# The last layer's first two prologues inside attention's last turns, in one block, and the parameter chain behind the last root

## The edit

Attention and layer 3 become one block. Layer 3's tiles are allocated ahead, in places of attention's tiles that its last turns no longer use; its loads are issued in two groups in attention's SyncE stream; and tables (`POOL_LAST`, `ACT_LAST`, `PE_LAST`, `DVE_LAST`) name the attention steps behind which each engine takes a prologue step of layer 3's batches 0 and 1. Other PSUM banks serve these two batches. In the first block, parts 2 to 4 of the parameter chain move one turn later in GpSimd's table, TensorE's and VectorE's steps of it move later too, and one DMA group of attention (`nkeep` 0) goes ahead of the chain's stores.

```diff
 POOL_TURN = (
-    ("rgg", 0, 1), ("s5p", 1, 1), ("s5p", 2, 1), ("s5p", 3, 1), ("s5p", 4, 1), ("sgn", 1, 3), ...
+    ("rgg", 0, 1), ("s5p", 1, 1), ("s5p", 2, 0), ("s5p", 3, 0), ("s5p", 4, 0), ("sgn", 1, 3), ...
 PE_TURN
-    ... ("hq", 5, 0), ("f1", 7, -2), ("y2", 2, 0), ("proj", 0, 2),
-    ("hq", 6, 0), ("turn2", 0, -1), ("s5p", 0, -1), ("hq", 7, 0), ...
+    ... ("hq", 5, 0), ("f1", 7, -2), ("s5p", 0, -2), ("y2", 2, 0), ("proj", 0, 2),
+    ("hq", 6, 0), ("turn2", 0, -1), ("hq", 7, 0), ...
 DVE_TURN
-    ("x3", 0, -4), ("xw", 1, 1), ... ("x3", 1, -4), ("s5p", 0, -3), ("niv", 1, 0),
+    ("x3", 0, -4), ("s5p", 0, -4), ("xw", 1, 1), ... ("x3", 1, -4), ("niv", 1, 0),
-SP_BESIDE = ((("dup", 0, 0), ("dup", 1, 0)), (("nkeep", 0, 0), ("nkeep", 1, 0)))
+SP_BESIDE = ((("dup", 0, 0), ("dup", 1, 0), ("nkeep", 0, 0)), (("nkeep", 1, 0),))
...
-    def sync(sp, items):
+    def sync(sp, items, final=None):
         for stage, n, e in items:
+            if final and (stage, n, e) == ("gate2", 0, B - 1):
+                final.loads2(sp)
...
+                if final and (n, e) == (NG - 1, B - 1):
+                    final.loads1(sp)
...
+            if final:
+                final.pool(pool, POOL_LAST.get((stage, n, e), ()))
...
+            if final:
+                final.act(act, ACT_LAST.get((stage, n, e), ()))
...
+            if final:
+                final.pe(pe, PE_LAST.get((stage, n, e), ()))
...
+            if final:
+                final.dve(dve, DVE_LAST.get((stage, n, e), ()))
+
+    def front_free(eng):
+
+        for used, e, n in ((st_ready, B - 2, UNITS), (pv_ready, B - 2, NG * T), (qk_turned, B - 1, 2 * T), (turned, B - 1, KD), (qkv_ready, B - 1, T)):
+            eng.wait_ge(used.sem, used.at(e, n))
+        eng.wait_ge(dup_loaded.sem, dup_loaded.at(B, 0))
+
+    def odd_free(eng):
+
+        eng.wait_ge(st_ready.sem, st_ready.at(B - 1, UNITS))
+
+    def banks_free(pe, which):
+
+        for used, e, n in {"front": ((max_ready, B - 1, UNITS), (nT_ready, B - 1, NG), (v_ready, B - 1, T)), "scores": ((exp_ready, B - 1, UNITS),),
+                           "sums": ((add2_ready, B - 2, T),), "mlp": ((ou_ready, B - 1, NG), (add2_ready, B - 1, T))}[which]:
+            pe.wait_ge(used.sem, used.at(e, n))
...
+    def turn_bank(e, k):
+        return 4 + k if e >= 2 else k if e else 7 * k
+
+    def bu_bank(e):
+        return 7 if e < 2 else 6
+
+    def s5_bank(e, pair):
+        return 7 - pair if e else (2, 7)[pair]
+
+    def turn2_bank(e, k):
+        return 4 + k if e else k
+
+    def loads1(sp):
+
+        pre = "L3_cond_"
+        att.front_free(sp)
+        sp.dma_start(arena_c[:, 0:PREP3], prep3).then_inc(consts_loaded, 16)
...
+    def loads2(sp):
+
+        pre = "L3_cond_"
+        att.odd_free(sp)
...
+        sp.dma_start(w_1, io[pre + "W1"].rearrange("(k p) n -> p k n", p=P)).then_inc(mlp_loaded, 16)
+        sp.dma_start(w_2, io[pre + "W2"].rearrange("(k p) n -> p k n", p=P)).then_inc(mlp_loaded, 16)
...
+    def late(table):
+        for stage, n, e in steps(table):
+            if (stage, n, e) not in EARLY3:
+                yield stage, n, e
+
+    with nc.Block() as block:
...
+        @block.tensor
+        def _(pe):
+            att.pe(pe, turns(), last)
+            last.pe(pe, late(PE_TURN3))
...
+POOL_LAST = {
+    ("stats2", 0, B - 2): (("root", 0, 0),),
+    ("end", 0, B - 2): (("shift", 0, 0),),
+    ("stats2", 0, B - 1): (("root", 0, 1),),
+    ("end", 3, B - 2): (*(("x1", n, 0) for n in range(T)), ("root2", 0, 0), ("shift", 0, 1))}
+ACT_LAST = {
+    ("st", 39, B - 1): (("turn", 0, 0),),
+    ("f1", 3, B - 1): (("turn", 0, 1),),
+    ("f1", 7, B - 1): (("turn2", 0, 0),)}
+PE_LAST = {
+    ("f2", 3, B - 2): (("turn", 0, 0),),
+    ("f2", 4, B - 2): (("bu", 0, 0),),
+    ("f1", 0, B - 1): (("s5", 0, 0),),
+    ("f1", 2, B - 1): (("turn", 0, 1),),
+    ("f1", 4, B - 1): (("bu", 0, 1),),
+    ("f2", 7, B - 1): (("turn2", 0, 0),)}
+DVE_LAST = {
+    ("nkeep", 3, B - 1): (("stats", 0, 0), ("xn", 0, 0)),
+    ("end", 0, B - 2): (("skip", 0, 0),),
+    ("divide", 1, B - 1): (("scan", 0, 0), ("skip", 1, 0)),
+    ("hn", 0, B - 1): (("stats", 0, 1), ("xn", 0, 1)),
+    ("end", 3, B - 2): (("add", 0, 0), ("add", 1, 0), ("skip", 0, 1), ("stats2", 0, 0), ("hn", 0, 0), ("scan", 0, 1), ("skip", 1, 1))}
...
         reset_semaphores(nc, middle)
-        layer2(nc, att)
-        reset_semaphores(nc, start)
-        layer3(nc, ident, mods, skip3, arena_b, arena_c, x_res, out, psum)
+        last = last_layer(nc, io, mods, mod3, prep3, skip3, arena_b, arena_c, x_res, out, ident, psum, att, last_tiles(nc))
...
+            layers23(nc, att, last)
```

More of the change, by code:

```diff
@@ L2012, in act, with pe @@
                                ACT.Copy).then_inc(early_ready.sem, 1)
-    def pe(pe, items):
+            if final:
+                final.act(act, ACT_LAST.get((stage, n, e), ()))
+    def pe(pe, items, final=None):
         for stage, n, e in items:
@@ L2313, with x_done @@
+    def x_done(dve, e):
+        dve.wait_ge(x_ready.sem, x_ready.at(e, T))
+    return Programs(sync, pool, act, pe, dve, rest=rest, front_free=front_free, odd_free=odd_free, banks_free=banks_free, x_done=x_done)
 PE_TURN3 = (
@@ new lines, with last_tiles, tile @@
+LAST_TILES = (
+    ("skip", (P, B, 2, D)), ("xn", (P, T, D)), ("xT", (P, KD, L)), ("hn", (P, T, D)), ("hT", (P, KD, L)), ("sk", (P, T, D)),
+    ("wc", (P, L)), ("ws", (P, L)), ("v", (P, L)), ("xs", (P, L)), ("small", (P, 128)))
+def last_tiles(nc):
+    def tile(stack, name, shape):
+        return stack.enter_context(nc.sbuf_tensor("l3_" + name, list(shape), F32))
+    with ExitStack() as ctx:
+        tile(ctx, "kept", (P, 256))
+        tiles = {name: tile(ctx, name, shape) for name, shape in LAST_TILES}
+    with ExitStack() as ctx:
+        tile(ctx, "front", (P, FRONT_BYTES // 4))
+        tile(ctx, "values", (P, T, VSTEP * HEADS + BLOCK - VSTEP))
+        tiles["gu"], tiles["add2"] = tile(ctx, "gu", (P, KF, L)), tile(ctx, "add2", (P, T, D))
+    return tiles
@@ new lines, in last_layer, with sem, sig, x_tile @@
+def last_layer(nc, io, mods, mod3, prep3, skip3, arena_b, arena_c, x_res, out, ident, psum, att, tiles):
+    def sem(name):
+        return nc.alloc_semaphore("l3_" + name)
+    def sig(name, per=T, step=1):
+        return Signal(nc, "l3_" + name, per, step)
+    w_1, w_2, gate_bc = view(arena_b, 0, KD, FF), view(arena_b, KD * FF, KF, D), view(arena_b, GATE_AT, 2, B, D)
+    w_in, w_out = view(arena_c, W_IN_AT, KD, P), arena_c[:, W_OUT_AT:W_OUT_AT + D]
+    cosT, sinT, decay = arena_c[:, COS_AT:COS_AT + L], arena_c[:, SIN_AT:SIN_AT + L], arena_c[:, DECAY_AT:DECAY_AT + 1]
+    b_1, b_2 = arena_c[:, B1_AT:B1_AT + KF], arena_c[:, B2_AT:B2_AT + D]
+    scale1, shift1, scale2, shift2 = (mods[:, i, :, :] for i in range(4, 8))
+    small = Small(tiles["small"])
+    half = small(T)
+    bn, mv, var, rstd = small(T, 6), small(T, 2), small(T), small(T)
+    bn2, mv2, var2, rstd2 = small(T, 6), small(T, 2), small(T), small(T)
+    skip, xn, xT, hn, hT, sk = (tiles[name] for name in ("skip", "xn", "xT", "hn", "hT", "sk"))
+    wc, ws, v, xs, gu, add2 = (tiles[name] for name in ("wc", "ws", "v", "xs", "gu", "add2"))
+    add = view(arena_c, B1_AT + KF, T, D)
+    half_ready, consts_loaded, gates_loaded, mlp_loaded = sem("half_ready"), sem("consts_loaded"), sem("gates_loaded"), sem("mlp_loaded")
+    skip_loaded = [sem("skip0_loaded"), sem("skip_loaded")]
+    stats, rstd_ready, xn_ready, turned, xT_ready = sig("stats"), sig("rstd_ready", 1), sig("xn_ready"), sig("turned", KD), sig("xT_ready", KD)
+    shift_ready, skip_ready, bu_ready, xs_ready = sig("shift_ready", 1), sig("skip_ready", 1), sig("bu_ready", 1), sig("xs_ready", 1)
+    s5_ready, add1_ready, x1_ready = sig("s5_ready", T // 2), sig("add1_ready", T // 2), sig("x1_ready")
+    stats2, rstd2_ready, xn2_ready, turned2, hT_ready = sig("stats2"), sig("rstd2_ready", 1), sig("xn2_ready"), sig("turned2", KD), sig("hT_ready", KD)
+    f1_ready, gu_ready, f2_ready, add2_ready, y_ready, stored = (
+        sig("f1_ready", KF), sig("gu_ready", KF), sig("f2_ready"), sig("add2_ready"), sig("y_ready"), sig("stored", 1, 16))
+    dve_chain, pool_chain = Chain(nc.vector, sem("dve_step")), Chain(nc.gpsimd, sem("pool_step"))
+    def x_tile(e, t):
+        return x_res[:, (e * T + t) * D:(e * T + t + 1) * D]
+    def x_batch(e):
+        return x_res[:, e * T * D:(e + 1) * T * D].rearrange("p (t d) -> p t d", t=T)
+    def skip_row(e, i):
+        return skip[:, e, i:i + 1, :].to_broadcast([P, T, D])
+    def turn_bank(e, k):
[10 more added lines that the diff above has]
+        sp.dma_start(arena_c[:, 0:PREP3], prep3).then_inc(consts_loaded, 16)
+        sp.dma_start(arena_c[:, B2_AT:B2_AT + D], row_of(io[pre + "b2"]).to_broadcast([P, D])).then_inc(consts_loaded, 16)
+        sp.dma_start(arena_c[:, B1_AT:B1_AT + KF], io[pre + "b1_col"]).then_inc(consts_loaded, 16)
+        rows = skip3.rearrange("(a i k b) n -> a b i k n", a=1, i=2, k=KD)
```

(220 more changed lines are left out.)

216 lines of the change are left out of this document (10 added, 206 removed), and 8 rows, old and new, of tables (DVE_TURN, PE_TURN, POOL_TURN).

## The computation

```python
# layer 2, end
xn = layer_norm(x, norm2_g, norm2_b) * (1 + scale_mlp[:, None, :]) + shift_mlp[:, None, :]
mlp = jax.nn.gelu(xn @ W1, approximate=False) @ W2
x = x + gate_mlp[:, None, :] * mlp

# layer 3
y_mod = _ln(y) * (1 + scale_a[:, None]) + shift_a[:, None]
a_y = _s5(y_mod, Lam_re, Lam_im, B_re, B_im, C_re, C_im, D_diag, log_step)
y = y + gate_a[:, None] * a_y
y_norm = _ln(y) * (1 + scale_c[:, None]) + shift_c[:, None]
y_mod = y_norm * (1 + scale_ff[:, None]) + shift_ff[:, None]
h = jax.nn.gelu(y_mod @ W1 + b1)
ff_y = h @ W2 + b2
return y + gate_ff[:, None] * ff_y

# _s5: a diagonal complex recurrence over the 512 positions
Lam_bar = jnp.exp(Lam * dt)
B_bar = ((Lam_bar - 1.0) / Lam)[:, None] * Bc
Bu = jnp.einsum('bld,pd->blp', u.astype(B_bar.dtype), B_bar)
_, xs = jax.lax.associative_scan(binop, (A, Bu), axis=1)
return 2.0 * jnp.einsum('blp,dp->bld', xs, Cc).real + D_diag * u
```

## Baseline

| what | us |
|---|---|
| median of 3 runs | 2031.35 (2030.01 to 2032.34) |
| the profiled execution | 2035.37 |
| its span | 2033.6 |
| TensorE busy | 1760.4 (87%) |
| VectorE busy | 1350.7 (66%) |
| ScalarE busy | 1107.3 (54%) |
| GpSimd busy | 621.5 (31%) |

### Its profile

The page is one execution under the profiler, slowest core; times in us unless marked ns, Lnnn a source line. Parts: engine busy times, 40 slices in busy tenths (PEclk is TensorE's granted clock), DMA queues, the critical chain, the costliest instruction groups (busy, mean ns, idle before and its releaser), DMA issues. The chain is left out here.

```text
span 2033.6 us, 25679 instructions
## 1 busy us (share of the span) xinstructions
PE 1760.4 (87%) x8444; PEld 1055.6 (52%) x8463; DVE 1350.7 (66%) x2873; ACT 1107.3 (54%) x2117; POOL 621.5 (31%) x874
## 2 busy tenths in 40 slices
PE   2376677999999999578989999999999998599998
PEld 1154455667667666343435454545454435366666
DVE  5745888988886756257868686767677621675650
ACT  6534667877877653114675757575757572122221
POOL 0235655746744545410001010101010101344442
PEclk9756778999999999798999999999999999699999
DMA  9440000000000012203030303030303003100000
GB/s 374 122 142 1 18 10 19 19 1 19 14 1 14 19 29 62 54 1 62 5 68 2 68 2 67 3 67 3 65 4 65 5 6 104 42 11 21 11 21 21
DMA packets 94422, 83.57 MB, mean 41 GB/s; under 512 B 9881, under 2 KB 87842, under 8 KB 94034
## 3 DMA queue, kind: packets, MB, share of 16 engines
q1 hardware_dynamic: 94192, 81.91, 14.7%
q10 hardware_dynamic: 98, 0.03, 0.0%
HBM read 51.26 MB, written 5.09 MB: 28 GB/s over the span
## 5 line engine op out<-in xcount | busy, mean ns | idle before, releaser
L2183 DVE TENSOR_REDUCE l_small<-k_psum 128x1 f32<-128x512 f32 x512 | 329.2, 684 | 132.3 <-PE k_psum L2149 129.4
L1976 ACT ACTIVATE l_prob<-k_psum 128x512 f32<-128x512 f32 x512 | 286.4, 596 | 179.2 <-PE k_psum L2026 176.0
L1966 POOL TENSOR_TENSOR k_x_res<-k_x_res,k_arena_a 128x256 f32<-128x256 f32 x32 | 23.2, 726 | 466.9 <-DVE k_arena_a L2227 466.9
L2035 PE MATMUL k_psum<-l_prob,l_v 128*32 128x512 f32 x1024 | 138.1, 612 | 0.2
L2096 PE MATMUL k_psum<-k_arena_a,l_gu 128*128 128x256 f32 x512 | 133.8, 390 | 0.7 <-ACT l_gu L1992 0.7
L88 PE MATMUL k_psum<-l_turned_over,k_arena_a 128*128 128x512 f32 x256 | 120.4, 596 | 4.2 <-ACT l_gu L1992 4.2
L1461 PE MATMUL k_psum<-l_w_f,k_arena_b 128*128 128x256 f32 x512 | 121.9, 383 | 0.3 <-ACT k_arena_b L1274 0.3
L88 PE MATMUL k_psum<-k_arena_b,l_w_f 128*128 128x512 f32 x256 | 121.3, 601 | 0.0
L88 PE MATMUL k_psum<-l_hT,k_arena_b 128*128 128x512 f32 x256 | 115.8, 598 | 0.9 <-ACT l_hT L2432 0.9
L2486 PE MATMUL k_psum<-k_arena_b,l_gu 128*128 128x256 f32 x512 | 113.2, 379 | 1.5 <-DVE l_add L2541 1.5
L2096 PEld LDWEIGHTS k_psum<-k_arena_a,l_gu 128*128 128x128 f32 x512 | 96.8, 195 | 19.2 <-ACT l_gu L1992 1.5
(11 more groups left out here) (389 smaller groups left out, 3904.9 us busy)
## 6 DMA issues: line engine op xcount, KB each, us to landing
su_raw<-in_L_cond_wa SPq DMA_DIRECT2D x6, 1536.0 KB, 22.1
k_arena_b<-k_arena_c SPq DMA_DIRECT2D x32, 192.0 KB, 3.5
k_x_res<-in_x SPq DMA_DIRECT2D x1, 4096.0 KB, 19.5
k_arena_b<-k_arena_c SPq DMA_DIRECT2D x32, 128.0 KB, 3.2
out<-k_x_res SPq DMA_DIRECT2D x8, 512.0 KB, 2.9
l_mod_mlp<-mod SPq DMA_DIRECT2D x8, 384.0 KB, 3.6
l_qT<-k_arena_c SPq DMA_DIRECT2D x16, 192.0 KB, 3.6
l_kT<-k_arena_c SPq DMA_DIRECT2D x16, 192.0 KB, 3.3
```

The lines of the kernel that those rows point to most:

```text
L1966: pool.tensor_tensor(x_tile(e, n), x_tile(e, n), add2[:], ALU.add).then_inc(x_ready.sem, 1)
L1976: act.activation(prob[:, s % 2, j, :], psum[:, 2 + n % 2, :], ACT.Exp, scale=float(HD) ** -0.5).then_inc(exp_ready.sem, 1)
L2035: last = pe.matmul(psum[j * BLOCK:(j + 1) * BLOCK, 4, :], v[e % 2][:, kt, at:at + BLOCK], prob[:, n % 2, j, :], start=(kt == 0), stop=(kt ...
L2183: dve.tensor_reduce(mx[:, n % T, n // T:n // T + 1], psum[:, n % 2, :], AX.X, ALU.max).then_inc(max_ready.sem, 1)
```

## Expected

Two stretches of idle TensorE were taken to decide: the first block's end (20.15 us) and the opening of the last layer (30.4 us plus 1.5 us, 31.9 us). 2031.35 - 20.15 - 31.9 = 1979 us, range 1971 to 1993.

## Measured

The kernel now needs 2.3% less time.

The changed kernel takes 1985.78 us (median of 4 runs, 1980.96 to 1986.35) against 2030.68 us before (4 runs, 2029.47 to 2032.34): a ratio of 0.9772, 95% interval 0.9749 to 0.9796, 44.9 us less.

A forecast was written before the change was run, and what follows sets the result against it.

The forecast's parts named there:

- 20.15 us for the end of the first block: End of first block: TensorE idles until ScalarE scales the last batch's rows; queuing the chain behind the root saves 20.15 us.
- The check that the prediction made of the deferred work: GpSimd after the root: chain and memset run to about 853 us, before the second product needs GpSimd at 864 us.
- 39.4 us less 9 us of moved TensorE work, 30.4 us, for the seam: Attention's last product to last layer's first wide product: 39.4 us in series moves into attention; TensorE's 9 us stays, leaving 30.4.
- The 1.1 us for a group: Moved steps in attention's last turns: each of three transpose groups costs TensorE about 1.1 us, estimated from four in 1.12.
- 1.5 us for the slow first multiplies behind the gap: Last layer's start: first eight multiplies after the gap take 5.09 us against 3.60 us later, giving back 1.5 us.
- The way to 2057 us: Slower case, chance 0.03: moved chain and memset (36.7 us) stall TensorE, late loads keep the 39.4 us, 9 us paid twice.

## Looking back

### Why the prediction was right, and where it was off

The main cause of the measured outcome is that TensorE no longer waits through two serial stretches. The larger one is layer 3's opening, two prologues in series behind attention: with the one block and the early loads kept but the prologues run behind attention again, the kernel took 2015.29 us, so overlapping them is worth 29.5 us of the 44.9 us. The other is the 20.15 us for which TensorE idled at the end of the first block; that idling is gone, but a new wait took part of it back, and the stretch around it became 13.5 us shorter. With only the seam between attention and layer 3 changed the kernel gained 32.2 us, with only the parameter chain moved 8.0 us.

**The total.** Forecast were 1979 us and a range of 1971 to 1993; measured were 1985.78 us. Direction and mechanism held, and one term of the sum, the first of those below, was too large by 6.6 us.

**The step that was mis-sized: 20.15 us for the end of the first block.** The reasoning was that a reciprocal root waited in GpSimd's queue behind a parameter chain of 30 us and a memset of 6.92 us, though its input was ready, and that putting the chain behind the root frees all of TensorE's 20.15 us of waiting. The freeing was right: in the changed kernel the root follows its input within half a microsecond, and TensorE goes on without the gap. But net the stretch between the same two instructions became only 13.5 us shorter (103.61 to 90.14 us). The check that the prediction made of the deferred work, that GpSimd is through before its next result is needed, was right as well: its additions were done at 847.65 us, and VectorE first reads their result at 867.30 us. What it left out is that GpSimd's work can hold VectorE while nothing waits for a result of it. Before, the memset of 6.92 us ran while VectorE idled (31.77 us without an instruction); moved, it met a chain of five tiny VectorE operations, held one of them (0.17 us of work) for 6.88 us, and TensorE waited 6.62 us and then ran some microseconds at a granted clock of 0.56. With GpSimd's memset kept clear of these operations the kernel took 1976.82 us against 1986.65 us for the changed kernel beside it, and the same stretch was 81.88 us: 21.7 us shorter than before, the 20.15 us that were forecast and about 1.6 us more. The first sixteen multiplies behind the old gap took 5.25 us, and take 3.72 us with no gap ahead of them: 1.5 us of the kind that the prediction counted at the other gap and not at this one.

The Trainium skill, "SBUF — State Buffer", section "Who interferes with whom", states that VectorE and GpSimd share a pair of SBUF ports, held as a whole by whichever instruction has it, that a tensor_scalar or a cast in a two-port mode blocks against GpSimd, and that a tensor_reduce never does on trn2. The trace agrees: the tensor_scalar was held for 6.88 us, a cast for 6.95 us when the memset came 3 us later, and the reductions beside the memset took 0.67 to 0.69 us each, as without it. That these small operations run in such a mode no row shows by itself.

**39.4 us less 9 us of moved TensorE work, 30.4 us, for the seam.** The moved work came out as sized: its six groups take 1.04, 1.88, 1.89, 1.04, 1.98 and 1.04 us in the changed kernel, 8.9 us. For the transposes that was partly luck. The 1.1 us for a group was read from four transposes behind a gap (1.12 us). A group has eight, which took 1.97 us behind gaps in two of the three groups before and take 1.04 us without a gap now: half the number at the slower pace came to nearly the same. Between the head of attention and layer 3's first wide product 26.6 us went in the first trace of the changed kernel, 28.0 us in the second, and 30.6 us with the seam changed alone. Most of that spread lies ahead of the seam. One product of TensorE that waits 2.43 us on ScalarE, ahead of the first moved step of TensorE, comes between 743.8 and 746.2 us after attention's memset in the eight traces. From it to layer 3's first wide product it was 119.1 us before, 88.5 to 88.8 us in four traces with the overlap, and 90.5 us in the first trace of the changed kernel. So the overlap gave 30.3 to 30.6 us in four traces and 28.6 us in one: the term was right. What makes the spread ahead of it is not shown.

**1.5 us for the slow first multiplies behind the gap.** Layer 3 from its first wide product on became 3.3 us shorter (263.0 to 259.7 us). The first eight multiplies give the 1.5 us that were forecast (5.09 to 3.60 us). Another 1.5 us is a wait of TensorE on VectorE in layer 3's second products, which the page of the kernel before shows and that of the changed kernel does not. The prediction had no term for it. The early steps are not its cause: with the one block kept but the prologues run behind attention again, that wait is gone too, and what removes it is not shown.

**The way to 2057 us.** It asked for late loads and for a stall of 36.7 us on the moved chain. Neither came: the loads of the wide weights were issued at 1669 to 1672 us, more than 50 us before their use, and of the 36.7 us only the memset is seen to delay TensorE, by 6.62 us of waiting and the slow clock behind it.

### What to carry to other kernels

A queue that runs in order makes short work wait for long work in front of it: look for the wait whose input was ready long ago, and move the long work behind it. Then look at where the long work lands, and not only at who needs its result: on GpSimd, at which VectorE operations run at that time. Serial openings of a next layer are worth their whole gap less what the bounding engine must still do, if the engines that carry them have room in the layer before: here 39.4 us less 9 us, of which 28.6 to 30.6 us came.

### What the runs showed of the hardware

A memset of GpSimd on 3 partitions (6.92 us) held a VectorE operation on 128x16 elements until it ended, in five traces of kernels that let the two meet: a tensor_scalar in four of them, a cast in one. The held operation appears in the profile as busy (6.88 to 7.01 us), not as waiting; in one of the five it is recorded as starting 0.05 us ahead of the memset. Beside GpSimd's additions of 128x256 the same small operations took 0.58 to 0.73 us instead of 0.17 to 0.18 us. Reductions from PSUM kept their usual length of 0.66 to 0.69 us beside either.

A wait of TensorE of 6.76 us cost more than itself: without it the same stretch was 9.5 us shorter, and four products behind it took 3.78 us instead of 1.98 us. The mean granted clock behind the wait was 0.56 in one trace, close to the lower of the two levels; in the trace with the memset apart it was 1.00 at the same time.

Traces differ by several microseconds ahead of nearly all that was changed: the same instruction came between 795.9 and 806.1 us in eight traces of seven kernels, and the four runs of one kernel, that with the seam changed alone, lie between 1992.15 and 2003.01 us. A change of this size is read more surely from the length between two instructions of one trace than from the totals.
